# A twelve-sublayer transformer kernel: context work of the first cross attention spread over its steps, and most operand stacks of a self attention laid out by DMA

## The diff under test

In sublayer 1: ahead of it TensorE makes only the context's keys (`ctx_keys_pe`). The queries of the first token half come between the two halves of the context's values, those of the second half in step 0 of the loop. The features, the centring of the output weights (three groups), the late context products and the three rounds of transposes are spread over steps 0 to 8, with the ScalarE and VectorE parts beside them, and the PSUM banks reassigned.

In sublayer 3: only the first four stacks are made by selecting matmuls. The rest of both operands is written by SyncE's DMA from `parts` to a DRAM scratch (12 DMAs), and read back into `stacks` (16 DMAs), laid out as the products ask; the products are reordered so that runs of them are contiguous. Units of the second group of heads and later ones wait for all 16 to have landed. The stacking steps leave the loop, heads are renumbered between the two 64-row halves, and the division writes its result in two pieces.

```diff
-        OUT_GROUPS = ((3, range(0, 2)), (5, range(2, 6)), (4, range(6, 10)), (2, range(10, OUT_BLOCKS)))
+        OUT_GROUPS = ((3, range(0, 2)), (2, range(2, 6)), (3, range(6, 10)), (2, range(10, OUT_BLOCKS)))
...
+        def ctx_keys_pe(pe):
+            pe.wait_ge(sig("ctx_normed"), 1)
+            pe.wait_ge(sig("out_kept"), OUT_FIRST_KEPT)
+            loaded(pe, "l0x_kv")
+            for n in range(4):
+                mm = nc.tensor.matmul(bank[3][:, M * n:M * n + M], w("l0x_kv", P * n, P * n + P), ctx_n[:, 0:M], start=True, stop=True)
+            mm.then_inc(sig("ctx_products"), 1)
...
+        def ctx_values_pe(pe, half):
+            for j in range(PART_CHUNKS):
+                hs, rows = heads_of(j, PART), rows_of(j, PART)
+                at = 512 + 64 * (PART * half + hs[0])
+                mm = nc.tensor.matmul(vals0_psum(half, j)[0:rows, :], ctx_n[:, P * j:P * j + rows],
+                                      w("l0x_kv", at, at + 64 * len(hs)), start=True, stop=True)
+            if half == 1:
+                mm.then_inc(sig("ctx_products"), 1)
...
+        OUT_STEPS, LATE_STEP, ROUND_STEPS = (1, 2, 4), 6, (5, 7, 8)
+        def ctx_beside_pe(pe, step):
+            if step == 0:
+                l0x_q_pe(pe, 1)
+            if step == 1:
+                ctx_features_pe(pe)
+            if step in OUT_STEPS:
+                n = OUT_STEPS.index(step) + 1
+                if n < 3:
+                    l0x.wait(pe, "q_kept", 2)
+                    pe.wait_ge(sig("l0x_q_kept_too"), 2)
+                else:
+                    pe.wait_ge(sig("out_kept"), OUT_FIRST_KEPT + 1)
+                out_pe(pe, n)
+            if step == 2:
+                pe.wait_ge(sig("ctx_vals_kept"), 1)
+                x_ready(pe, batch[1], 1)
+            if step == LATE_STEP:
+                ctx_late_pe(pe)
+            if step == LATE_STEP + 1:
+                pe.wait_ge(sig("ctx_vals2_kept"), 1)
+            if step in ROUND_STEPS:
+                n = ROUND_STEPS.index(step)
+                pe.wait_ge(sig("ctx_kept"), 4 + n)
+                for i, (half, j) in enumerate(L3_ROUNDS[n]):
+                    mm = nc.tensor.transpose(bank[7][0:rows_of(j), P * i:P * i + P], feats3[:, half, P * j:P * j + rows_of(j)], ident)
                 mm.then_inc(sig("ctx_products"), 1)
-
-        def ctx_round_act(act, step):
-            if step < len(L3_ROUNDS):
-                act.wait_ge(sig("ctx_products"), 5 + step)
+            if step == ROUND_STEPS[-1] + 1:
+                pe.wait_ge(sig("ctx_kept"), 4 + len(L3_ROUNDS))
...
+        def ctx_beside_act(act, step):
+            if step == 0:
+                l0x_q_keep(act, act_copy, 1, 0).then_inc(sig("cross_q_kept"), 1)
+            if step in OUT_STEPS:
+                out_act(act, OUT_STEPS.index(step) + 1)
+            if 2 <= step < 5:
+                ctx_act(act, step - 2)
+            if step in ROUND_STEPS:
+                n = ROUND_STEPS.index(step)
+                act.wait_ge(sig("ctx_products"), (4, 6, 7)[n])
                 act.wait_ge(sig("filled"), 9)
...
+        def ctx_beside_dve(dve, step):
+            if step == 0:
+                ctx_values_dve(dve)
+                l0x_q_keep(dve, nc.vector.tensor_copy, 1, 1).then_inc(sig("l0x_q_kept_too"), 1)
+            if step == LATE_STEP:
+                ctx_late_dve(dve)
...
+        def l0x_q_pe(pe, s):
+            pe.wait_ge(sig("pre_normed"), s + 1)
+            if s == 1:
+                pe.wait_ge(sig("kheads0"), 1)
+            for n in range(4):
+                mm = nc.tensor.matmul(l0x_q_psum(s, n // 2)[:, n % 2, :], w("l0x_q", P * n, P * n + P), batch[s].resid, start=True, stop=True)
+                if n % 2:
+                    mm.then_inc(sig("cross_q_made"), 1)
         def l0x_pe(pe):
-            pe.wait_ge(sig("ctx_kept"), 4)
-            for n in (2, 3):
-                out_pe(pe, n)
+            ctx_values_pe(pe, 0)
             loaded(pe, "l0x_q")
-
-            pe.wait_ge(sig("ctx_vals2_kept"), 1)
-            pe.wait_ge(sig("out_kept"), OUT_KEPT)
-            for s, st in enumerate(batch):
-                pe.wait_ge(sig("pre_normed"), s + 1)
-                for n in range(4):
-                    mm = nc.tensor.matmul(l0x_q_psum(s, n // 2)[:, n % 2, :], w("l0x_q", P * n, P * n + P), st.resid, start=True, stop=True)
-                    if n % 2:
-                        mm.then_inc(sig("cross_q_made"), 1)
-            for st in batch:
-                x_ready(pe, st, 1)
-            cross_pe(pe, l0x, ctx_round_pe)
+            l0x_q_pe(pe, 0)
+            ctx_values_pe(pe, 1)
+            cross_pe(pe, l0x, ctx_beside_pe)
...
-            for n in (2, 3):
-                out_act(act, n)
-            for s in range(2):
-                l0x_q_keep(act, act_copy, s, 0).then_inc(sig("cross_q_kept"), 1)
-            cross_act(act, l0x, ctx_round_act)
+            l0x_q_keep(act, act_copy, 0, 0).then_inc(sig("cross_q_kept"), 1)
+            cross_act(act, l0x, ctx_beside_act)
         def l0x_dve(dve):
-            for s in range(2):
-                l0x_q_keep(dve, nc.vector.tensor_copy, s, 1).then_inc(sig("l0x_q_kept_too"), 1)
-            cross_dve(dve, l0x)
+            l0x_q_keep(dve, nc.vector.tensor_copy, 0, 1).then_inc(sig("l0x_q_kept_too"), 1)
+            cross_dve(dve, l0x, ctx_beside_dve)
...
-        PRODUCTS = [(0, 0), (0, 1), (1, 0), (1, 1), (0, 2), (2, 0), (1, 2), (2, 1)]
+        PRODUCTS = [(1, 0), (2, 1), (0, 2), (0, 0), (1, 1), (1, 2), (2, 0), (0, 1)]
         ROWS = 8 * len(PRODUCTS)
-        select = w_sb[:, LAST_START:LAST_START + 3 * 16 * ROWS].bitcast(BF16).rearrange("p (a s h r) -> p a s h r", a=2, s=3, h=16)
-        assert LAST_START + 3 * 16 * ROWS <= COL["l0f_g"][0]
+        BY_SELECT = 2
+        select = w_sb[:, LAST_START:LAST_START + 3 * 2 * BY_SELECT * ROWS].bitcast(BF16)\
+            .rearrange("p (a s h r) -> p a s h r", a=2, s=3, h=2 * BY_SELECT)
...
+        laid_out = nc.dram_tensor("laid_out", [2, 2, 3, 8, HALF - BY_SELECT, T], BF16).ap()
+        def part_runs(which):
+            runs, first = [], 0
+            for g in range(1, len(PRODUCTS) + 1):
+                if g == len(PRODUCTS) or PRODUCTS[g][1 - which] != PRODUCTS[g - 1][1 - which] + 1:
+                    runs.append((first, g, PRODUCTS[first][1 - which]))
+                    first = g
+            return runs
+        def l1a_stacks_out_sp(sp, which, s):
+            for b in range(2):
+                sp.dma_start(laid_out[which, b, s].rearrange("d n t -> n d t"),
+                             parts[which][ROWS * b + 8 * BY_SELECT:ROWS * b + ROWS, s, :]).then_inc(sig("l1a_laid_out%d" % which), 16)
+        def l1a_stacks_back_sp(sp, which):
+            sp.wait_ge(sig("l1a_laid_out%d" % which), 16 * 2 * 3)
+            for g0, g1, s in part_runs(which):
+                for b in range(2):
+                    sp.dma_start(stacks[which][ROWS * b + 8 * g0:ROWS * b + 8 * g1, BY_SELECT:, :],
+                                 laid_out[which, b, s:s + g1 - g0].rearrange("s d n t -> (s d) n t")).then_inc(sig("l1a_stacked_late"), 16)
+        def l1a_stacks_sp(sp):
+            for which in range(2):
+                sp.wait_ge(sig("l1a_gelu"), (2, 5)[which])
+                l1a_stacks_out_sp(sp, which, 0)
+            for which in range(2):
+                sp.wait_ge(sig("l1a_gelu"), 6 + which)
+                l1a_stacks_out_sp(sp, which, 1)
+            for which in range(2):
+                sp.wait_ge(sig("l1a_turned"), 9 + which)
+                l1a_stacks_out_sp(sp, which, 2)
+            for which in range(2):
+                l1a_stacks_back_sp(sp, which)
+        STACKED_LATE = 16 * 2 * sum(len(part_runs(which)) for which in range(2))
...
-                    pe.wait_ge(sig("l1a_stacked_dve"), pair + 1)
-                    pe.wait_ge(sig("l1a_stacked_act"), pair + 1)
+                    if pair < BY_SELECT:
+                        pe.wait_ge(sig("l1a_stacked_dve"), pair + 1)
+                        pe.wait_ge(sig("l1a_stacked_act"), pair + 1)
+                    else:
+                        pe.wait_ge(sig("l1a_stacked_late"), STACKED_LATE)
...
-                    if stack_at(u) is not None:
-
-                        turned = u // HG_UNITS - (u % HG_UNITS < STACK_STEPS[-1])
-                        if turned >= 1:
-                            pe.wait_ge(sig("self_divided"), turned)
-                        l1a_stack_pe(pe, stack_at(u))
...
-                    nc.vector.tensor_tensor(narrow_out[:, tiles[0]:tiles[-1] + 1, SLOT * hg:SLOT * hg + SLOT]
-                                            .rearrange("p t (h d) -> p t h d", h=HEADS4),
-                                            o[:, :, 0:8].rearrange("p (t h) d -> p t h d", t=nt),
-                                            r.rearrange("p (t h) -> p t h", t=nt).unsqueeze(3).broadcast_to([P, nt, HEADS4, 8]),
-                                            ALU.mult).then_inc(sig("self_divided"), 1)
```

(81 more changed lines are left out.)

32 lines of the change are left out of this document (9 added, 23 removed).

## The computation

```python
def _L0_xattn_ref(x, context, ...):            # sublayer 1, 8 heads of 64
    xn = _layer_norm(x, g1, b1)
    cn = _layer_norm(context, g2, b2)
    q = xn @ Wq                                # 128 -> 512
    k, v = jnp.split(cn @ Wkv, 2, axis=-1)
    ...                                        # softmax(q k^T / 8) v, @ Wout + bout

def _L1_attn_ref(x, ...):                      # sublayer 3, 16 heads of 8, causal
    ...
    q = _gelu(jnp.concatenate([q_c, q_r], axis=-1)).reshape(b, s, H, HD).transpose(0, 2, 1, 3)
    k = _gelu(jnp.concatenate([k_c, k_r], axis=-1)).reshape(b, s, H, HD).transpose(0, 2, 1, 3)
    scores = jnp.einsum('bhqd,bhkd->bhqk', q, k) * scale
    causal = jnp.triu(jnp.ones((s, s), dtype=bool), k=1)
    scores = jnp.where(causal[None, None], -jnp.inf, scores)
    attn = jax.nn.softmax(scores, axis=-1)
    out = jnp.einsum('bhqk,bhkd->bhqd', attn, v)
    ...
    return out @ wo + bo

x = _layernorm(x + _L0_attn_ref(x, ...))
x = _layernorm(x + _L0_xattn_ref(x, ctx_1024, ...))
x = _layernorm(x + _L0_ffn_ref(x, ...))
x = _layernorm(x + _L1_attn_ref(x, ...))
...
```

## Baseline

| | |
|---|---|
| time, median of 2 runs | 337.76 us (337.44 to 338.08) |
| the profiled execution's own time | 337.87 us |
| its span, slowest core | 335.9 us |
| spans of the 8 cores | 330.1 to 335.9 us |
| TensorE (PE) busy | 300.2 us (89%) |
| VectorE (DVE) / ScalarE (ACT) / GpSimd (POOL) busy | 54% / 51% / 17% |
| chain that ended last | PE 60%, DVE 16%, ACT 9%, issue 7% |
| sublayer 1, first query matmul to last unit weighted | 31.65 to 55.5 us of the span |
| sublayer 3's loop, first score to last weighted unit | 120.6 to 187.6 us of the span |

### One profiled run, no edit

How to read it: one execution, slowest core, us unless ns; L and a number is a source line. 1 busy time by engine, 2 the same in 40 slices (tenths; PEclk the granted TensorE clock), 3 DMA queues, 4 the chain that set the end, 5 groups by cost and what they waited for, 6 DMA issues and landing times.

```text
span 335.9 us, 5175 instructions; the slowest of 8 cores (330.1 to 335.9 us)
## 1 busy us (share of the span) xinstructions
PE 300.2 (89%) x1909; PEld 188.3 (56%) x1909; DVE 180.6 (54%) x388; ACT 169.8 (51%) x347; POOL 58.7 (17%) x79
## 2 busy tenths in 40 slices
PE   6697799999988889989999889988988898998987
PEld 2476688544454335555555548963454464455785
DVE  0554564385665857767777258616741216614352
ACT  3336542557453656657577536554663174533422
POOL 1643099105689300000000000000000000000000
PEclk9699999999999989999999999999999999999799
DMA  7995000000000000000000054000000000000000
GB/s 164 326 327 206 0 2 3 0 2 0 0 0 0 1 2 0 3 2 0 2 3 0 3 196 204 0 2 1 0 2 0 0 0 2 3 0 0 2 0 8
DMA packets 2328, 12.30 MB, mean 37 GB/s; under 512 B 512, under 2 KB 640, under 8 KB 1920
## 3 DMA queue, kind: packets, MB, share of 16 engines
q1 hardware_dynamic: 2304, 11.98, 10.8%
HBM read 11.91 MB, written 0.07 MB: 36 GB/s over the span
## 4 chain that ended last, share of the span: by engine, by line
PE 60%; DVE 16%; ACT 9%; issue 7%; POOL 3%; DMA 3%; SPq 1%; DVEq 0%; ACTq 0%; POOLq 0%
PE psum L806 5%; PE psum L1339 5%; PE psum L218 4%; PE psum L1320 4%; PE psum L1219 3%; PE psum L742 3%; PE psum L989 3%; PE psum L1400 3%; POOL big L1111 3%; DMA w_sb<-in_weights 3%; PE psum L230 3%; PE psum L755 2%; PE psum L1323 2%; PE psum L2105 2%; ACT squares L243 2%
## 5 line engine op out<-in xcount | busy, mean ns | idle before, releaser
L218 PE MATMUL psum<-ident 128*128 128x512 bf16 x188 | 50.4, 383 | 0.0
L1461 DVE TENSOR_REDUCE negmax<-psum 128x1 f32<-128x384 f32 (+3 forms) x48 | 28.6, 598 | 12.5 <-PE psum L1323 12.3
L989 PE MATMUL psum<-x_pad,w_sb 128*128 128x512 f32 x64 | 29.3, 598 | 0.5 <-DVE big L1061 0.5
L1428 ACT ACTIVATE expd<-psum,negmax 128x384 f32<-128x384 f32 (+3 forms) x41 | 21.1, 541 | 14.7 <-DVE negmax L1461 14.5
L218 PEld LDWEIGHTS psum<-ident 128*128 128x128 bf16 x188 | 18.4, 100 | 16.2 <-issue 2.2
L806 PE MATMUL psum<-vals,probT 128*128 128x27 f32 (+7 forms) x148 | 20.5, 276 | 0.0
L1766 POOL MEMSET big<- 128x4 f32 x1 | 0.1, 104 | 114.3 <-DVE x_pad L309 114.3
L852 DVE TENSOR_REDUCE smax<-psum 128x4 f32<-128x308 f32 x28 | 13.2, 472 | 12.4 <-PE psum L742 12.4
L806 PEld LDWEIGHTS psum<-vals,probT 128*128 128x128 f32 (+1 forms) x148 | 18.4, 191 | 2.1 <-issue 2.0
L742 PE MATMUL psum<-kheads,qT 128*128 128x308 f32 (+1 forms) x72 | 19.1, 383 | 0.3
L989 PEld LDWEIGHTS psum<-x_pad,w_sb 128*128 128x128 f32 x64 | 11.4, 190 | 13.2 <-issue 8.6
(11 more groups left out here) (383 smaller groups left out, 619.1 us busy)
## 6 DMA issues: line engine op xcount, KB each, us to landing
w_sb<-in_weights SPq DMA_DIRECT2D x1, 3264.0 KB, 11.7
w_sb<-in_weights SPq DMA_DIRECT2D x1, 2048.0 KB, 17.2
w_sb<-in_weights SPq DMA_DIRECT2D x1, 1104.0 KB, 19.9
w_sb<-in_weights SPq DMA_DIRECT2D x1, 896.0 KB, 9.6
w_sb<-in_weights SPq DMA_DIRECT2D x1, 832.0 KB, 22.1
w_sb<-in_weights SPq DMA_DIRECT2D x1, 720.0 KB, 23.2
w_sb<-in_weights SPq DMA_DIRECT2D x1, 704.0 KB, 11.5
ints_sb<-in_ints SPq DMA_DIRECT2D x1, 512.0 KB, 10.9
```

What stands on the lines that cost most here:

```text
L218: nc.tensor.matmul(bank[b].rearrange("p (n c) -> p n c", n=4), ident16[:, :], ident16[:, :].unsqueeze(1).broadcast_to([P, 4, P]), start=Tr ...
L989: nc.tensor.matmul(bank[n], w("l0f_w1", 512 * e + P * blk, 512 * e + P * blk + P), x_all, start=True, stop=True)\
L1428: ins = nc.scalar.activation(l1a_exp[u % 3][:, keys * n:keys * n + keys], bank[u % 3][:, keys * n:keys * n + keys], ACT.Exp, bias=negmax[u ...
L1461: nc.vector.tensor_reduce(negmax[u % 3][:, 0:nh], bank[u % 3][:, 0:nh * keys].rearrange("p (h k) -> p h k", h=nh), X, ALU.max, negate=True ...
```

## Timing with the edit

The kernel now needs 1.2% less time.

The changed kernel takes 333.88 us (median of 11 runs, 332.06 to 334.2), against 337.66 us (10 runs) for the kernel before on the same chips: a ratio of 0.988, 95% interval 0.9858 to 0.9903, so 3.8 us less. About 9 were forecast.

What follows compares the result with a forecast made beforehand. TensorE was taken to bound both places; 1.5 (context) + 11 (stacks) - 1.5 (VectorE) - 0.5 (divisions) - 1.5 (stall) = 9 us gained, so 328.8 us, 8 times in 10 between 323.5 and 334.0 us.

Steps and rivals of the forecast that it cites:

- Removing twelve stacks from the loop: Sublayer 3's loop: 10.4 us of TensorE matmuls and 1.3 us or more of waits for copies leave, about 11 us gained.
- 1.5 and 0.5 given back: Sublayer 3: units of 512 keys press VectorE, about 1.5 us lost; divisions in two pieces give back 0.5 us at the end.
- The stall: Sublayer 3, before the second group of heads: TensorE waits for stacks coming by DMA, 1.5 us lost.
- the last landing: Sublayer 3's DMA: last stacks land about 130 to 132 us, while the second group of heads would start near 130 us.
- the 5 us for the data: Sublayer 3's DMA: reading back 1.5 MB at 325 GB/s takes an estimated 5 us.
- The clock: Sublayer 3: the prediction's sum held no term for TensorE's clock; the wait for stacks was counted as 1.5 us of stall.
- The context work: Sublayer 1 and ahead of it: moved work fills TensorE's 3.9 us of gaps; some 2 could come back, 1.5 us counted.
- The gap in which the pipeline fills: Sublayer 1, 35.4 to 41.2 us: TensorE's 1.9 us of idle time nearly closes.
- the branch would start 3.9 us earlier: Ahead of sublayer 1's norm: about 3.9 of TensorE's 6.4 us move behind the norm, which finishes that much earlier.
- The opposite outcome: 28 small DMAs land 15 us late, stopping sublayer 3's loop; context pieces stall sublayer 1's: about 345 us; chance of slower 0.04.

## Afterwards

### Why the prediction missed

**Main cause.** The change was worth 7.5 us on a core in sublayer 3, and about 5.5 of them were lost again right there, to stacks that land late and to TensorE's clock. On six of the eight cores TensorE stood idle 1.5 to 3.7 us for the stacks that come by DMA, and then its clock was granted at half for 7.5 to 11 us. On the other two the clock had fallen before, at the start of the loop, for 14 and 17.5 us. From its first projection to its output branch, sublayer 3 took 79.9 us before and a median of 78.0 after. With the DMAs and their wait taken out it took 72.4 us on the cores that kept the full clock; with them and the clock kept up by unread matmuls under the wait 75.1; and with twelve unread matmuls at the loop's start, four under the wait and two DMA queues, 74.8 to 75.5 on all eight cores. That last kernel took 329.45 us, the changed one 333.88, the kernel before 337.66; about 1.1 us of its gain lie ahead of sublayer 3, where the second queue moved work of GpSimd out of VectorE's way.

**Removing twelve stacks from the loop: 11 us, less 1.5 and 0.5 given back, 9 without a stall.** It gave 7.5, with the DMAs taken out and at the full clock. The direction was right and the term somewhat too large: 0.92 us a stack was counted, and 0.75 net of what is given back. On one core of each kernel at the full clock, the first seven stacks of the loop cost 0.70 us each (from the first projection to the first group's transposes 37.1 us before, 32.2 without), the next four 0.69 (17.2 and 14.4 us), and the last nothing (14.4 in both). So of the 0.87 us that a stack kept TensorE busy, 0.70 counted for eleven of them and nothing for the twelfth. The trace of before alone would not have shown this: its two stretches differ by 2.7 us for three stacks, which makes 11 us for twelve, as forecast. What VectorE and the division in two pieces gave back was not measured apart.

**The stall: 1.5 us.** It was 2.7, or a little less, with the clock held by unread matmuls. The prediction had the last landing at 130 to 132 us; it was 132.7 to 135.7 on the cores whose chain of waits runs through it. Two steps of it failed. The writes were reckoned at the 0.42 us of a large load's issue and took 0.7 us each. And the 5 us for the data took the weights' 325 GB/s; here the DMA engines of the slowest core, busy without a pause, moved 160 GB/s. The second counts for more: with the DMAs issued by two engines the last issue came 4.1 us sooner and the last landing 1.0 us, measured from the first projection on one core. The Trainium skill, DMA: Bandwidth & Descriptors, section Issuing engines are not separate DMA queues, says that issuing from several engines saves only the sequencers' time, as all run on the same 16 DMA engines. The run with two queues agrees: of those 4.1 us 1.0 arrived.

**The clock: not in the sum.** This is the term that turned a gain of 7.5 - 2.7 us into 2, and the step of the prediction that failed most: it priced the wait as idle time and put the clock at nothing. On one core, TensorE was idle for 3.0 us between 130 and 136 us and then had a granted clock of 0.50 from 136 to 142, 1.2 GHz where it had 2.4; transposes of the same four blocks went from 0.45 to 0.85 us. The Trainium skill, TensorE: Matmul & The Clock Gate, section HAM oscillation — how this bites in real kernels, tells of a kernel whose waits for DMA drop the array to half rate, so that the work behind each wait starts cold. The runs here agree: the twelve unread matmuls under the wait kept 1.00 on seven of eight cores at 136 to 142 us, with the DMAs as they were. The stacks that left also fed TensorE at the loop's start: without DMAs two cores of eight still fell to 0.50, for 17 us from 120 and 122 us on, and took 78.2 and 78.3 us in place of 72.4; with three unread matmuls after four of the first units none did, and all took 73.9. Such falls at the loop's start were there before the change too, but on 1 of 8 cores, for 4 us and at a price of 1.6. As the kernel is as slow as its slowest core, one core of eight with a long fall is enough to hide the gain.

**The context work: 1.5 us out of filled gaps.** With that part alone the kernel took 0.4% less (interval 0.1 to 0.8), 1.4 us. The size agrees and the reason was wrong. No gap was filled on balance: TensorE idled 4.2 us up to sublayer 1's end before and 4.7 after, on a core at the full clock in both. The gap in which the pipeline fills did close, as forecast (1.9 us to 0.35), but others opened. The step that failed is that the branch would start 3.9 us earlier. It started 1.2 us earlier on that core, because VectorE's convolution, hidden until then, ended last, and TensorE idled 1.1 us for it. From there to sublayer 3's first projection that core then took 87.3 us and not 85.2, for the moved work now stood in sublayer 1's loop. What was won lies with the slow cores: TensorE had bounded the start, and the two cores with a clock of 0.58 and 0.65 there began their branch at 23.5 and 24.0 us, the others at 20.2 to 21.2. With VectorE as the bound, cores at 0.57 to 0.79 began at 19.0 to 21.0.

**The opposite outcome**, small DMAs so late that the kernel gets slower, had the right mechanism in small: the last landing was 1 to 6 us later than reckoned and not 15.

Added up, the terms as measured are 1.4 for the context work, 7.5 for the loop, less 2.7 for the stall and 2.9 for the clock on the median core (78.0 - 75.1): 3.3 us, against 3.8 for the kernel, which goes by its slowest core.

What stays open: why the last stack of the loop cost nothing; what makes the clock fall on some cores and not on others of the same execution; and how the late landing divides between the size of the pieces and the other cores' traffic. The 1112 packets that the changed kernel moves more carry 2.16 MB, 1.9 KB each, which would fit the first, but was not tried.

### What to carry to other kernels

When work leaves TensorE in a stretch that then waits for a DMA, add the clock to the sum: the wait is paid once as idle time and again as several microseconds at half rate (here 2.7 and 2.9 us). An engine's busy time is a first price for work in a loop that it bounds; some pieces of it can be hidden all the same, so compare like stretches with and without the work, and count how many pieces each holds. An edit that gives an engine a new duty also moves its old ones: see what these ran beside. And when the bounding engine is relieved, name the engine that will end last in its place; on several cores, ask what the slowest core gains, not the median one.

### What the runs showed of the hardware

An issue of a write of 48 rows of 1 KB cost SyncE 0.70 us (median of 12 on one core, 0.69 to 0.84), a read with 6 KB a partition 0.36 us (16 on that core, 0.30 to 0.46; 0.42 on another); the large loads had 0.42. The same two additions of VectorE, 128x512 in f32, took 0.98 and 1.06 us while GpSimd rounded weights and 0.69 each when that work stood elsewhere. The granted clock of a core fell in a stretch in which TensorE idled only 1 us of 6 (without DMAs, core 3: 5.01 busy of 6 from 118 to 124 us, 0.50 from 124 on), while core 4 with the same program, busy 4.61 of the same 6, kept 1.00. The eight cores of one execution differ in this, so one core's profile is not enough.
